# Transposes moved from TensorE to DMA transfers, and query projections placed between feed-forward matmuls, in an attention and feed-forward layer on eight cores

**Trace summary.** The page is one execution under the profiler, slowest core; times in us unless marked ns, Lnnn a source line. Parts: engine busy times, 40 slices in busy tenths (PEclk is TensorE's granted clock), DMA queues, the critical chain, the costliest instruction groups (busy, mean ns, idle before and its releaser), DMA issues.

```text
span 2381.8 us, 45721 instructions; the slowest of 8 cores (2352.5 to 2381.8 us)
## 1 busy us (share of the span) xinstructions
PE 2006.2 (84%) x17732; PEld 994.7 (42%) x17732; DVE 1288.9 (54%) x1821; ACT 1419.3 (60%) x1466; POOL 130.0 (5%) x109
## 2 busy tenths in 40 slices
PE   3646776678897998899997999899897999999888
PEld 2223343334444444444443444444443444444344
DVE  5456887855356444545455444635445535445563
ACT  5467675665766666667664566557664677773120
POOL 1410111100001000000001000100001000000000
PEclk9767898899999999999998889999998999999999
DMA  9499554500111001110121001110122010001100
GB/s 304 148 316 332 210 179 148 174 17 19 46 35 73 28 19 45 72 63 19 45 72 60 14 18 47 62 63 19 45 72 63 19 46 23 23 19 45 45 10 27
DMA packets 40226, 183.56 MB, mean 77 GB/s; under 512 B 4304, under 2 KB 4560, under 8 KB 32208
## 3 DMA queue, kind: packets, MB, share of 16 engines
q1 hardware_dynamic: 40016, 180.64, 22.6%
HBM read 143.93 MB, written 36.70 MB: 76 GB/s over the span
## 4 chain that ended last, share of the span: by engine, by line
PE 68%; DVE 15%; issue 8%; ACT 5%; DMA 2%; POOL 1%; DVEq 0%; ACTq 0%; SPq 0%; POOLq 0%
PE PA L894 19%; PE PA L874 17%; PE PS L760 9%; PE PV L776 8%; PE PA L855 5%; PE PA L827 4%; ACT P L929 3%; DMA X<-x 2%; PE PA L883 2%; PE PA L800 2%; DVE QH L1189 2%; DVE HT L1292 2%; DVE s_tmp L1267 1%; PE PA L836 1%; DVE s_am L1227 1%
## 5 line engine op out<-in xcount | busy, mean ns | idle before, releaser
L929 ACT ACTIVATE P<-PS,s_nbnd 128x1024 bf16<-128x1024 f32 x1024 | 1080.3, 1113 | 541.7 <-PE PS L760 539.7
L874 PE MATMUL PA<-W,YB 128*128 128x512 fp8e4 x2048 | 489.9, 385 | 26.7 <-DVE H L1260 14.7
L894 PE MATMUL PA<-W,HT 128*128 128x512 fp8e4 x2048 | 490.7, 388 | 17.9 <-DVE HT L1292 17.9
L760 PE MATMUL PS<-QB,K 64*128 64x512 bf16 x2048 | 340.2, 398 | 75.4 <-ACT P L929 72.3
L776 PEld LDWEIGHTS PV<-V,P 128*128 128x128 bf16 x8192 | 313.5, 100 | 183.3 <-issue 123.8
L776 PE MATMUL PV<-V,P 128*128 128x65 bf16 x8192 | 347.0, 197 | 40.5 <-DVE AO L1086 40.5
L1260 DVE TENSOR_SCALAR H<-PA,s_c 128x512 f32<-128x512 f32 x256 | 190.9, 749 | 349.7 <-PE PA L874 349.7
L874 PEld LDWEIGHTS PA<-W,YB 128*128 128x128 bf16 x2048 | 185.1, 99 | 280.9 <-issue 105.5
L894 PEld LDWEIGHTS PA<-W,HT 128*128 128x128 bf16 x2048 | 188.7, 99 | 260.9 <-issue 86.3
L1298 DVE SCALAR_TENSOR_TENSOR X<-PA,s_c,X 128x512 f32<-128x512 f32 x64 | 48.0, 750 | 317.6 <-PE PA L894 317.6
L937 ACT ACTIVATE H<-H 128x2048 f32<-128x2048 f32 x64 | 118.7, 1902 | 87.5 <-DVE H L1260 87.3
(11 more groups left out here) (125 smaller groups left out, 1436.6 us busy)
## 6 DMA issues: line engine op xcount, KB each, us to landing
X<-x SPq DMA_DIRECT2D x56, 512.0 KB, 6.0
W<-w1t SPq DMA_DIRECT2D x18, 1024.0 KB, 12.4
y<-X SPq DMA_DIRECT2D x32, 512.0 KB, 2.6
H<-w2t SPq DMA_DIRECT2D x14, 1024.0 KB, 10.5
WR<-scr_wo SPq DMA_DIRECT2D x6, 2048.0 KB, 8.5
W<-w2t SPq DMA_DIRECT2D x10, 1024.0 KB, 20.4
WR<-scr_wq SPq DMA_DIRECT2D x5, 2048.0 KB, 9.9
H<-w1t SPq DMA_DIRECT2D x8, 1024.0 KB, 15.2
```

The costliest lines, as they stand in the source:

```text
L760: ins = q.matmul(out=PS[:, i % 2, 512 * r:512 * r + 512], lhsT=K[64 * r:64 * r + 64, s, pr, 128 * kt:128 * kt + 128], rhs=QBc[p % 2][64 * ...
L874: ins = q.matmul(out=o, lhsT=YT[:, c], rhs=W1[:, c, 512 * n:512 * n + 512], start=(c == 0), stop=(c == 7))
L894: ins = q.matmul(out=o, lhsT=HTc[:, c], rhs=W2[:, c, 512 * h:512 * h + 512], start=(c == 0), stop=(c == 31))
L929: q.activation(out=P[:, i % 4], in_=PS[:, i % 2], func=AF.Exp, bias=nbnd[:, 0:1], scale=0.125).then_inc(sems["EXP"], 1)
```

**Timings so far.**

| | before |
|---|---|
| time, median of 3 (range) | 2452.1 us (2368.16 to 2454.94) |
| profiled execution: time / span of its slowest core | 2383.32 / 2381.8 us |
| TensorE matmuls busy | 2006.2 us (84%) |
| VectorE busy | 1288.9 us (54%) |
| ScalarE busy | 1419.3 us (60%) |
| chain that ended last | TensorE 68%, VectorE 15%, issue 8%, ScalarE 5%, DMA 2% |
| hardware DMA queue | 180.64 MB, 22.6% of 16 engines |

**Computes.**

```python
# x: (16, 2048, 1024) float32; per core 2 sequences = 32 tiles of 128 rows
def attn(x):                       # 16 heads of 64, 4 key/value groups
    xn = layernorm(x)
    q = layernorm_per_head(xn @ Wq)
    k, v = split(xn @ Wkv)         # k: layernorm per head
    return softmax(q @ k.T / 8) @ v @ Wout
def quant_act(x):                  # per row
    scale = 127.0 / max(max(abs(x)), 1e-5)
    return clip(round(x * scale), -128, 127) / scale
def bitlinear(x, w):               # w in {-1, 0, 1} times mean(abs(w))
    return quant_act(x) @ quant_weight(w).T
def ffn(x):                        # 1024 -> 4096 -> 1024
    return bitlinear(gelu(bitlinear(x, w1)), w2)
x = x + attn(layernorm(x))
x = x + ffn(layernorm(x))
```

**Modification.** The transposes AT, YT and HT and their evictions are gone. The attention output is transposed by the transfer that loads it from HBM. The normalized tile and the hidden tile get a second VectorE pass that takes off the rounding constant and writes bf16 in place; a transfer from SBUF to SBUF (YTD, HTD) then transposes it. All these transfers are issued by SyncE. The transposed hidden tile has one buffer (two for the last tile), so HTD of a tile waits for the end of F2 of the tile before. In the five stages with query projections, these are placed between pieces of F1 and F2, and the WO of the next tile goes into the F1 that follows.

```diff
@@ -404,30 +395,43 @@
             for T in range(*TILES[p]):
                 new = p > 1 and T == TILES[p][0]
                 if T == 0:
-                    jobs += [(0.6, at_, 0)] + WO(0)
+                    jobs += WO(0) + [(0.0, ytd, 0)]
                 if new:
                     jobs += [(0.0, lao, T + 1)]
-                jobs += [(0.6, yt, T)]
-                out = [(0.6, at_, T + 1)] + WO(T + 1) if T + 1 < NT else []
-                if not new:
+                out = WO(T + 1) if T + 1 < NT else []
+                after = STAGE.get(p) == T - 1
+                if not new and not after:
                     jobs += out
                 stage = STAGE.get(p) == T
                 if stage:
                     jobs += [(0.0, put, "sp", "WRQ", p), (0.0, put, "sp", "LXT", p + 1)]
-                jobs += F1(T)
+                if stage:
+                    jobs += F1(T)[:6] + Q(A) + F1(T)[6:] + Q(A + 1) + F2(T - 1)[:4]
+                    jobs += [(0.0, ytd, T + 1), (0.6, qt, A)] + Q(A + 2) + [(0.6, qt, A + 1)] + Q(A + 3)
+                    jobs += [(0.0, put, "sp", "WRO", p)] + F2(T - 1)[4:]
+                    jobs += [(0.6, qt, A + 2), (0.6, qt, A + 3), (0.0, lao, T + 2)]
+                elif after:
+                    jobs += F1(T)[:4] + out + F1(T)[4:]
+                else:
+                    jobs += F1(T)
                 if new:
-                    jobs += HT(T - 1) + out
+                    jobs += out
                 if stage:
-                    jobs += HT(T - 1) + Q(A) + Q(A + 1) + Q(A + 2) + [(0.6, qt, A)] + Q(A + 3)
-                    jobs += [(0.0, put, "sp", "WRO", p), (0.6, qt, A + 1), (0.6, qt, A + 2)] + F2(T - 1)[:4] + [(0.6, qt, A + 3)]
-                    jobs += [(0.0, lao, T + 2)] + F2(T - 1)[4:]
+                    pass
                 else:
                     if T + 2 < NT and T + 2 < 4 * p:
                         jobs += [(0.0, lao, T + 2)]
-                    if T:
-                        jobs += F2(T - 1) if new else HT(T - 1) + F2(T - 1)
+                    tail = [(0.0, ytd, T + 1)] if T + 1 < NT else []
+                    if T == NT - 1:
+                        jobs += F2(T - 1)[:7] + [(0.0, htd, T)] + F2(T - 1)[7:]
+                    elif T:
+                        jobs += F2(T - 1)[:4] + tail + F2(T - 1)[4:]
+                    else:
+                        jobs += [gap(6.0)] + tail
+                if T + 1 < NT:
+                    jobs += [(0.0, htd, T)]
             if p == NB:
-                jobs += HT(NT - 1) + F2(NT - 1)
+                jobs += F2(NT - 1)
...
                 if T >= 2:
-                    sp.wait_ge("AT", T - 2)
-                q.dma_start(out=AOL[:, T % 2], in_=scr_ao[T // 4, :, 1024 * (T % 4):1024 * (T % 4) + 1024]
-                            ).then_inc(sems[f"LAO{T % 2}"], 16)
+                    sp.wait_ge("WO", T - 2, 1)
+                q.dma_start_transpose(out=AOT[:, T % 2], in_=scr_ao[T // 4, :, 1024 * (T % 4):1024 * (T % 4) + 1024]
+                                      ).then_inc(sems[f"LAO{T % 2}"], 16)
+            elif kind == "YTD":
+                T, = ix
+                sp.wait_ge("YQ", T)
+                if T >= 1:
+                    sp.wait_ge("F1", T - 1, 7)
+                q.dma_start_transpose(out=YT, in_=YQB).then_inc(sems["YTD"], 16)
+            elif kind == "HTD":
+                T, = ix
+                sp.wait_ge("HQ", T, 1)
+                if T == NT - 1:
+                    sp.wait_ge("PV", 128 * NB - 1)
+                elif T >= 1:
+                    sp.wait_ge("F2", T - 1, 1)
+                else:
+                    sp.wait_ge("SPL", 7)
+                q.dma_start_transpose(out=HTc[T == NT - 1], in_=HQB).then_inc(sems["HTD"], 16)
...
             elif kind == "WO":
                 T, h = ix
                 free("WO", T, h)
-                pe.wait_ge("ATE", T)
+                pe.wait_ge("LAO", T)
                 pe.wait_ge("WRO", stages(T) - 1)
...
             elif kind == "F1":
                 T, n = ix
                 free("F1", T, n)
-                pe.wait_ge("YTE", T)
+                pe.wait_ge("YTD", T)
                 pe.wait_ge("WT", 0, 15)
...
             elif kind in ("F2", "F2+"):
                 T, h, k = (*ix, 0) if kind == "F2" else ix
                 if k == 0:
                     free("F2", T, h)
-                    pe.wait_ge("HTE", T, 3)
+                    pe.wait_ge("HTD", T)
                     pe.wait_ge("WT", 1, 15)
                 o = bank(F32, "F2", T, h)
                 for c in range(8 * k, 8 * k + 8):
-                    ins = q.matmul(out=o, lhsT=HTc[:, c], rhs=W2[:, c, 512 * h:512 * h + 512],
+                    ins = q.matmul(out=o, lhsT=HTc[T == NT - 1][:, c], rhs=W2[:, c, 512 * h:512 * h + 512],
                                    start=(c == 0), stop=(c == 31))
                 if k == 3:
                     ins.then_inc(sems["F2"], 1)
...
-            elif kind == "ATE":
-                T, = ix
-                dve.wait_ge("AT", T)
-                dve.wait_ge("QN", 4 * stages(T) + 3)
-                if T >= 2:
-                    dve.wait_ge("WO", T - 2, 1)
-                q.tensor_copy(out=AOT[:, T % 2], in_=bank(BF16, "AT", T).rearrange("p (c w) -> p c w", w=128)
-                              ).then_inc(sems["ATE"], 1)
             elif kind == "WOE":
...
                 if T >= 1:
-                    dve.wait_ge("YT", T - 1)
+                    dve.wait_ge("YTD", T - 1)
...
-                q.tensor_scalar(out=YQ, in0=XC, scalar1=tmp[:, 2:3], scalar2=RND, op0=OP.mult,
-                                op1=OP.add).then_inc(sems["YQ"], 1)
-            elif kind == "YTE":
-                T, = ix
-                dve.wait_ge("YT", T)
-                if T >= 1:
-                    dve.wait_ge("F1", T - 1, 7)
-                q.tensor_scalar(out=YT, in0=bank(F16, "YT", T).rearrange("p (c w) -> p c w", w=128), scalar1=-RND,
-                                scalar2=None, op0=OP.add).then_inc(sems["YTE"], 1)
+                then(q.tensor_scalar(out=YQ, in0=XC, scalar1=tmp[:, 2:3], scalar2=RND, op0=OP.mult, op1=OP.add))
+                q.tensor_scalar(out=YQB, in0=YQ, scalar1=-RND, scalar2=None, op0=OP.add).then_inc(sems["YQ"], 1)
...
                 if T >= 1:
-                    dve.wait_ge("HT", T - 1, 2 * h + 1)
+                    dve.wait_ge("HTD", T - 1)
                 else:
                     dve.wait_ge("XT", 7, 3)
-                q.tensor_scalar(out=HQ[:, 2048 * h:2048 * h + 2048], in0=H[:, 2048 * h:2048 * h + 2048],
-                                scalar1=tmp[:, 7:8], scalar2=RND, op0=OP.mult, op1=OP.add).then_inc(sems["HQ"], 1)
-            elif kind == "HTE":
-                T, j = ix
-                dve.wait_ge("HT", T, j)
-                if T >= 1:
-                    dve.wait_ge("F2", T - 1, 1)
-                else:
-                    dve.wait_ge("SPL", 7)
-                q.tensor_scalar(out=HT[:, 1024 * j:1024 * j + 1024], in0=bank(F16, "HT", T, j), scalar1=-RND,
-                                scalar2=None, op0=OP.add).then_inc(sems["HTE"], 1)
+                then(q.tensor_scalar(out=HQ[:, 2048 * h:2048 * h + 2048], in0=H[:, 2048 * h:2048 * h + 2048],
+                                     scalar1=tmp[:, 7:8], scalar2=RND, op0=OP.mult, op1=OP.add))
+                q.tensor_scalar(out=HQB[:, 2048 * h:2048 * h + 2048], in0=HQ[:, 2048 * h:2048 * h + 2048],
+                                scalar1=-RND, scalar2=None, op0=OP.add).then_inc(sems["HQ"], 1)
```

More of the change, by code:

```diff
@@ L24 @@
 SLOTS = {"SG": 6, "SH": 4, "LK": 8, "LX": 4, "LAO": 2, "OUT": 4, "SPL": 4}
-DMA = ("CONST", "SG", "SH", "LK", "LX", "LAO", "AOS", "OUT", "SPL", "LXT", "WRO", "WRQ", "WQS", "WOS")
+DMA = ("CONST", "SG", "SH", "LK", "LX", "LAO", "AOS", "OUT", "SPL", "LXT", "WRO", "WRQ", "WQS", "WOS", "YTD", "HTD")
 TILES = {1: (0, 3), 2: (3, 7), 3: (7, 11), 4: (11, 15), 5: (15, 19), 6: (19, 23), 7: (23, 27), 8: (27, 32)}
@@ L30 @@
 FIRST = 24
-PE_JOBS = ("XT", "KV", "KT", "Q", "QT", "AT", "WO", "YT", "F1", "HT", "F2", "WS")
+PE_JOBS = ("XT", "KV", "KT", "Q", "QT", "WO", "F1", "F2", "WS")
 def by_act(m, r):
@@ L162, in lao @@
         put("sp", "LAO", T)
-    def at_(T):
-        put("pe", "AT", T)
-        put("dve", "ATE", T)
     def wo(T, h):
@@ L177, in wo, with ytd @@
             at(3, "dve", "YQ", T)
-    def yt(T):
+    def ytd(T):
         pl.need("YQ", T)
-        put("pe", "YT", T)
-        put("dve", "YTE", T)
+        put("sp", "YTD", T)
     def f1(T, n):
@@ L194, in f1, with htd @@
                 at(3 + h, "dve", "HQ", T, h)
[L196 to L199, removed]
+    def htd(T):
+        pl.need("HQ", T, 1)
+        put("sp", "HTD", T)
     def f2(T, h, k):
@@ L217, in F2 @@
         return [(2.0, f2, T, h, k) for h in (0, 1) for k in range(4)]
-    def HT(T):
-        return [(0.6, ht, T, j) for j in range(4)]
     def Q(T):
@@ L510, in build_program @@
```

(22 more changed lines are left out.)

**Predicted.** The prediction took TensorE to bound the kernel: 2383 - 116 - 40 - 40 + 35 + 15 is about 2240 us, put a little higher for small new waits, at 2255 us, 8 times in 10 between 2180 and 2400 us.

**Outcome.** New time over old: 0.9104, so faster.

| | before | after |
|---|---|---|
| time, median (range) | 2411.39 us (2368.16 to 2454.94) | 2156.96 us (2155.48 to 2159.15) |
| ratio of the undisturbed executions, 95% interval | | 0.9104 [0.9082, 0.9126] |
| profiled execution, span of its slowest core | 2381.8 us | 2157.6 us |
| TensorE busy | 2006.2 us (84%) | 1869.8 us (87%) |
| VectorE / ScalarE busy | 1288.9 / 1419.3 us | 1201.2 / 1416.3 us |

The kernel became 9.0% faster, beyond the low end of the range (2180 us). A fourth execution of the kernel before was added here, which is why its median isn't the 2452.1 us of above.

A forecast was written before the change was run, and what follows sets the result against it.

The forecast's parts named there:

- what sets the time: Where the change acts, TensorE sets the time, busy for 84% of the span, most of its work back to back.
- the transposes' size: On TensorE, three kinds of transposes removed: hidden tile 76.0 us, the other two about 20 us each, 116 us in all.
- the transfers stay hidden: Behind the hidden tile's transfer stands other TensorE work, so it can take twice the plain rate and mostly stay hidden.
- The strongest way to a slower kernel: Transposing transfers at a third of plain rate or less; 10 us stall in 31 tiles, near 2550 us; slower 0.21.
- the waits at evictions: On TensorE, short waits around the evictions of the removed transposes, some 40 us saved.
- what is given back: Scores wait longer for exponentials, about 35 us, and the last hidden tile's transfer lies open, about 15 us.
- the order of the queries: New order of query projections: waits before their transposes, about 57 us over five stages, of which 40 counted as saved.
- The base: The profiled execution of the kernel before, 2383 us, from which the forecast's terms were subtracted.

**Why the change gained 9%, and why the prediction fell short.**

**The main cause.** From the start of the feed-forward work on, TensorE sets the time, and the change relieved it of 119 us of work and 89 us of standing, 208 us of a 2352.5 us core. The work is the transposes: with only those of the hidden tile put back on TensorE and left unread, the kernel took 64 us more, and 98 us more with their evictions. The other two kinds weren't put back by themselves; theirs is the rest of the 119 us in the trace. The transfers that replaced them cost TensorE 13 us of waits from there on, and making them plain ones saved only 12 us in a kernel with the old order of queries. By parts, the transfers alone gave 126 us, the new order alone 34 us, and the order on top of the transfers 82 us.

**Right: what sets the time, and the transposes' size.** The prediction took the three kinds of transposes for 116 us of TensorE's path; its work became 119 us less.

**Right: the transfers stay hidden.** No row of the profile before had a price for a transposing transfer. The prediction bounded it by the plain load of 256 KB, 14 us for 1 MB; it took 8.4 us, against 6.0 us for a plain transfer of the same bytes within the chip's SBUF. Its cover, the time from its issue to the product that reads it, was taken as some 30 us. It was 37.6 us in the five query stages, but 21 to 28 us in nearly all tiles between them and 12 to 19 us in the last few, so the cover was taken too long for most tiles, and the short transfer made up for it. The strongest way to a slower kernel needed over 40 us per tile; nothing of it was there. Whether a transfer of such length would have cost what was forecast wasn't tried. The Trainium skill (Advanced Engine Details and Errata, X-Bar Transpose (TRN2)) says that transposing transfers are as fast as regular ones, some 90% of the rate of a copy; here the two times from issue to landing, 6.0 and 8.4 us, give 71%, and the measurement decides. By the figure of 1309 ns for 128x128 in the Trainium skill (VectorE: DVE Perf Modes, The three transpose paths), 32 blocks one after the other would take 42 us, an estimate from that page; the 8.4 us measured show that it doesn't scale by blocks.

**Too small: the waits at evictions.** The prediction counted 40 us. Before the change they add up to 56.9 us from 550 us on, and all of it went. With the hidden tile's transposes and evictions back, 34.5 us of such waits were there again, and the kernel took 34 us more than with the unread transposes.

**A little too large: what is given back.** The prediction took 35 us for scores that wait longer for exponentials and 15 us for the last transfer. From 550 us on it was 24 us and 8.3 us, with 4.9 us at another transfer (and 4.2 us at a third, ahead of 550 us). Over the whole span the scores' wait grew by 32 us, close to the forecast, but 8 us of that replaced other waits.

**The step that failed: the order of the queries.** The term was mis-sized: the prediction counted 40 of the 57 us of waits that the kernel before showed ahead of the query transposes. That is right for the kernel before: the new order alone, with all transposes on TensorE, gave 34 us. But with the transposes gone it is worth 82 us (2226.6 us with the old order, 2144.6 with the new). A wait was priced in a kernel that the other half of the change takes away. Without the transposes between them, four projected tiles in a row arrive at VectorE while it finds the maximum of the hidden tile and quantizes it. The sum of squares of a query queues behind that; ScalarE, which works in order, waited up to 10.4 us for it, 62.3 us in all, and the exponentials behind it came late; so did the scores on TensorE (85.5 us of waits, against 42.1 in the changed kernel). The same wait of ScalarE was there before the change, with 40.8 us, but the scores hardly felt it (18.5 us). Behind the wait that was looked at, TensorE's granted clock was also at its lower level for 8 us, and over the kernel TensorE was busy for 11 us longer than in the changed one.

With this group moved behind half of the second product, and the next output projection late enough for its load, a kernel with plain transfers went from 2215.0 to 2170.7 us: some 44 us are the collision with the hidden tile, and the scores' wait fell by 42 us. The move of the output projection has little part in that, since with the group moved alone the scores' wait had already fallen by 36 us; it was not measured by itself. The rest up to the changed kernel is 26 us, or 38 us with the 12 us of the transposing transfers, and 23.5 us of waits that four projections in a row still cost stand in that kernel's trace.

So the two halves of the change together exceed the sum of each alone by 48 us. In the waits, the new order cost the scores 17 us when the transposes were on TensorE and saved them 43 us when they weren't, which is 60 us; 34 us less of waits ahead of the query transposes were left for it to save (18.4 against 52.4); and in 7 us more it made TensorE's work shorter. These three give 33 us, and smaller waits the rest.

**The base.** The prediction started from a profiled execution whose slowest core had a granted clock of 0.88 between 1200 and 1500 us, where six of the eight cores had 0.98 or 0.99, and ended 29 us later than the least delayed core. Whether a kernel's own course of work has part in such a stretch wasn't tested; in the four executions of the changed kernel no core ended more than 13 us behind the least delayed one. Taken from the least delayed core, the forecast saving of 146 us (116 + 40 + 40 - 35 - 15) stands against a measured 208. In its own terms the missing 62 us are 18 us ahead of the query transposes (57.6 us gone, 40 counted), 17 us at the evictions, 11 us at the exponentials, 6 us that the products with V wait less, for which there was no term, 3 us of work, 2 us at the transfers, and 5 us of small waits.

**What to carry to other kernels.**

Where two parts of a change meet in the same stage, price each in the schedule that the other one leaves: removing work from the limiting engine brings its next jobs forward into what the other engines are doing then. Look there for an in-order engine that holds a small instruction of one chain ahead of the big ones of another; its wait is then paid by the limiting engine. And when moving a group of jobs, follow the load whose consumer comes next: 36 us gained in the scores' waits were once lost again to a load that came right ahead of its product.

**What the runs showed of the hardware.**

**VectorE and GpSimd on one query tile.** In the old order the product that normalizes a query (two operands in SBUF) took twice as long as in the new one. Before the change, and after it, 20 of them in the five stages on the least delayed core, with shortest, median and longest in ns:

```profile
L1189 DVE TENSOR_TENSOR QH<-XS,s_rq x20: 1212/2372/2917, 748.6 to 1792.9; 128x1024 bf16<-128x1024 f32 x20
```

```profile
L1181 DVE TENSOR_TENSOR QH<-XS,s_rq x20: 1212/1215/1225, 716.7 to 1629.0; 128x1024 bf16<-128x1024 f32 x20
```

Before the change GpSimd was squaring the next tile at that moment (on the slowest core):

```profile
1005.61 2.80 POOL L1059 TENSOR_TENSOR XQ<-XS 128x1024 f32<-128x1024 f32 x1 [9.22 <-DVE s_ssq L1181]
```

and VectorE's product:

```profile
1006.57 2.92 DVE L1189 TENSOR_TENSOR QH<-XS,s_rq 128x1024 bf16<-128x1024 f32 x1
```

It ends at 1009.49 us, 1.1 us after GpSimd's end at 1008.41, and the next two of this stage end 1.1 us after GpSimd's too (2.54 and 2.20 us long). That is about the 1.2 us that the product takes alone: it stood until GpSimd was done. The Trainium skill (SBUF — State Buffer, SBUF: two separate sides) has this as an exclusive lock, held for the whole instruction, between a GpSimd operation that reads SBUF and a VectorE one with two SBUF inputs; the trace agrees. It is 1 us for most of the 20 tiles and part of what the old order cost.

**The issue of a transposing transfer is long.** SyncE was busy for 5.0 to 6.9 us issuing the 1 MB one:

```profile
L720 SPq DMA_TRANSPOSE HT<-HQ x31: 4991/5777/6893, 538.0 to 2103.6; - x31
```

The plain ones around it took 0.3 to 0.5 us. In the stage shown above a load of X was issued right behind it, at 917.78 us, and TensorE waited for no load there. A queue with short, urgent loads could feel it; no run here has one.
